# Perceiver block on one core: stack rows eight partitions apart, the last key unit moved forward, value matmuls of one head in four column groups, TensorE's batches written out

### What is the reference?

```python
H = 16
dh = D // H                                   # D = 256
Qp = Q @ Wq + bq                              # Q: (8, 64, 256)
Kp = K @ Wk + bk                              # K: (8, 1601, 256)
Vp = Kp @ Wv + bv
Qh, Kh, Vh = (heads of Qp, Kp, Vp)
scores = jnp.einsum('bhqd,bhkd->bhqk', Qh, Kh) / math.sqrt(dh)
attn = jax.nn.softmax(scores, axis=-1)
Oh = Qh + jnp.einsum('bhqk,bhkd->bhqd', attn, Vh)
```

### What does the change do?

- `kst`, `qst` and `qb` have 128 partitions instead of 99 and 96. Slot rows stand at partitions 2 + slot + 8d (before: slot + 6d), the three rows for the maximum at partitions 0, 1 and 32 (before: 96 to 98); the rest is zeroed once at the start, on VectorE, GpSimd and ScalarE. Contraction is over all 128 rows. The maximum's rows are transposed and copied in two pieces.
- In `between_batches`, four score or value units instead of all that remain stand before the last `k` unit; the rest follows it.
- A value matmul treats one head (17 weight columns, 64 moving columns), four heads in the column groups at 0, 32, 64 and 96, where one treated two heads (34 weight columns, 128 moving), in two groups. `osb` is 512 columns wide and copied in one piece, its transposes are two instead of four. Bank 7 is zeroed once at the start.
- TensorE's batches are written out by a Python loop instead of a hardware loop over batches 1 to 7.

```diff
-        kst = ab("kst", [KR, H, SK], BF16)
-        qst = ab("qst", [KR, H, T], BF16)
-        qb = ab("qb", [QR, H, SQ], BF16)
+        kst = ab("kst", [P, H, SK + SK % 2], BF16)
+        qst = ab("qst", [P, H, T], BF16)
+        qb = ab("qb", [P, H, SQ], BF16)
...
-                elif unit_ != ("k", NKP - 1):
+                else:
                     at = EARLY + 4 * (n - early)
                     order += scores[at:at + 4]
-                else:
-                    order += scores[EARLY + 4 * (n - early):]
                 order.append(unit_)
-            return order
+            return order + scores[EARLY + 4 * (len(keys_) - early):]
...
-                        sp.dma_start(kst[slot:QR:6, g * HG + a * 4:g * HG + a * 4 + 4, :],
+                        sp.dma_start(kst[ROW + slot:P:GAP, g * HG + a * 4:g * HG + a * 4 + 4, 0:SK],
                                      k_scr[part, g * P + a * 64:g * P + a * 64 + 64, :].rearrange("(h d) n -> d h n", d=DH)
                                      ).then_inc(l_kst[2 * g + a], 16)
...
-                        act.activation(qst[QR:KR, n * HG:(n + 1) * HG, bass.ds(i * SQ, SQ)],
-                                       bank[0][:, 0:HG * SQ // 2].bitcast(BF16)[0:3, :]
-                                       .rearrange("p (h q) -> p h q", q=SQ), ACT.Copy).then_inc(s_mrow, 1)
+                        for r, m in ((0, ROW), (LOW, 1)):
+                            act.activation(qst[r:r + m, n * HG:(n + 1) * HG, bass.ds(i * SQ, SQ)],
+                                           bank[0][:, 0:HG * SQ // 2].bitcast(BF16)[r:r + m, :]
+                                           .rearrange("p (h q) -> p h q", q=SQ), ACT.Copy).then_inc(s_mrow, 1)
...
-                        for half in range(2):
-                            r = 64 * half
-                            act.activation(osb[r:r + 2 * VW, :], bkO[r:r + 2 * VW, :], ACT.Copy
-                                           ).then_inc(s_ocp, 1)
-
+                        act.activation(osb[:, :], bkO[:, 0:H // 4 * SQ], ACT.Copy).then_inc(s_ocp, 1)
+
+            act.wait_ge(s_const, 3)
+            act.activation(qst[:, :, :].rearrange("p h t -> p (h t)").bitcast(F32).rearrange("p (a b) -> p a b", b=P),
+                           ident[:, :].unsqueeze(1).broadcast_to([P, H * T // 2 // P, P]), ACT.Copy, scale=0.0
+                           ).then_inc(s_qzero, 1)
...
                         for j, t, place in unit(u):
-                            jj = g * NPJ + j
-                            r = 64 * (jj % 2)
-                            mm = pe.matmul(bkO[r:r + 2 * VW, (jj // 2) * P:(jj // 2 + 1) * P],
-                                           vaug[0:keys(t), t, 2 * jj:2 * jj + 2, :].rearrange("p h v -> p (h v)"),
-                                           prob[0:keys(t), n % RP, place * P:(place + 1) * P],
-                                           start=(t == 0 and jj < 2), stop=(t == KT - 1),
-                                           skip_group_check=True)
+                            for e in range(2):
+                                h = g * HG + 2 * j + e
+                                r = 32 * (h % 4)
+                                mm = pe.matmul(bkO[r:r + VW, (h // 4) * SQ:(h // 4 + 1) * SQ], vaug[0:keys(t), t, h, :],
+                                               prob[0:keys(t), n % RP, place * P + e * SQ:place * P + (e + 1) * SQ],
+                                               start=(t == 0 and h < 4), stop=(t == KT - 1), skip_group_check=True)
                         mm.then_inc(s_pv, 1)
...
-            over_batches(ET.PE, lambda i, first: body(i, first, batch_order(first)))
+            for i in range(NB):
+                body(i, i == 0, batch_order(i == 0))
...
+            dve.memset(kst[:, 0:HG, :].rearrange("p h n -> p (h n)").bitcast(F32), 0.0).then_inc(s_kzero, 1)
...
+            dve.memset(bkO[:, :], 0.0).then_inc(s_oz, 1)
```

More of the change, by code:

```diff
@@ L49, in perceiver_kernel @@
     NKP = 2 * NC
-    QR = 6 * DH
-    KR = QR + 3
+    PARTS = 6
+    GAP = P // DH
+    ROW = 2
+    LOW = 32
+    assert ROW + PARTS == GAP and LOW % GAP == 0
     VW = DH + 1
@@ L183, in perceiver_kernel @@
         vaug = ab("vaug", [P, KT, H, VW])
-        osb = ab("osb", [P, H // 4 * P])
+        osb = ab("osb", [P, H // 4 * SQ])
         prob = ab("prob", [P, RP, CH * P])
@@ L189, in perceiver_kernel @@
         mpt = ab("mpt", [P, NPJ, 4], BF16)
-        rec = ab("rec", [P, H // 4, 2])
+        rec = ab("rec", [P, H // 8, 4])
         attn.close()
@@ L231, in perceiver_kernel @@
         s_ones = sem("s_ones")
+        s_kzero = sem("s_kzero")
+        s_qzero = sem("s_qzero")
         s_kones = sem("s_kones")
@@ L287, in perceiver_kernel @@
         s_ocp = sem("s_ocp")
+        s_oz = sem("s_oz")
         s_otr = sem("s_otr")
@@ L1016, in _ @@
             sp.dma_start(bqc[:, :], bq.rearrange("(k p) -> p k", p=P), allow_slow_non_contiguous=True).then_inc(l_w, 16)
-            sp.wait_ge(s_kones, 1)
-            sp.dma_start(kst[QR:KR, 1:H, :], kst[QR:KR, 0:1, :].broadcast_to([KR - QR, H - 1, SK])
-                         ).then_inc(l_kones, 16)
             for n, vec in enumerate((bq, bv, bo, g0, b0, g1, b1)):
@@ L1053, in stack_keys @@
                     for slot, part in enumerate((0, 0, 0, 1, 1, 2)):
-                        sp.dma_start(kst[slot:QR:6, g * HG + a * 4:g * HG + a * 4 + 4, :],
+                        sp.dma_start(kst[ROW + slot:P:GAP, g * HG + a * 4:g * HG + a * 4 + 4, 0:SK],
                                      k_scr[part, g * P + a * 64:g * P + a * 64 + 64, :].rearrange("(h d) n -> d h n", d=DH)
                                      ).then_inc(l_kst[2 * g + a], 16)
+            sp.wait_ge(s_kzero, 2)
+            sp.wait_ge(s_kones, 2)
+            for r, n in ((0, ROW), (LOW, 1)):
+                sp.dma_start(kst[r:r + n, 1:H, 0:SK], kst[r:r + n, 0:1, 0:SK].broadcast_to([n, H - 1, SK])
+                             ).then_inc(l_kones, 16)
             sp.wait_ge(s_qparts, 1)
@@ L1063, in _ @@
             sp.wait_ge(l_qw, 48)
+            sp.wait_ge(s_qzero, 1)
             for slot, part in enumerate((0, 1, 2, 0, 1, 0)):
-                sp.dma_start(qst[slot:QR:6, :, :],
+                sp.dma_start(qst[ROW + slot:P:GAP, :, :],
                              q_scr[part].rearrange("(h d) t -> d h t", d=DH)).then_inc(l_qst, 16)
@@ L1087, in _ @@
             pool.wait_ge(s_const, 4)
-            pool.memset(kst[QR:KR, 0, :], 1.0).then_inc(s_kones, 1)
-            pool.wait_ge(s_kones, 1)
+            pool.memset(kst[:, HG:H, :].rearrange("p h n -> p (h n)").bitcast(F32), 0.0).then_inc(s_kzero, 1)
+            pool.wait_ge(s_kzero, 2)
+            for r, n in ((0, ROW), (LOW, 1)):
+                pool.memset(kst[r:r + n, 0, :], 1.0).then_inc(s_kones, 1)
+            pool.wait_ge(s_kones, 2)
             pool.wait_ge(s_half, 1)
@@ L1095, in batch_queries @@
             def batch_queries(i):
-                pool.tensor_copy(qb[:, :, :], qst[0:QR, :, bass.ds(i * SQ, SQ)]).then_inc(s_qb, 1)
+                pool.tensor_copy(qb[:, :, :], qst[:, :, bass.ds(i * SQ, SQ)]).then_inc(s_qb, 1)
             def body(i, first):
@@ L1116, in body @@
                     pool.memset(vaug[:, :, :, DH:VW], 1.0).then_inc(s_ones, 1)
-                    pool.memset(osb[:, :], 0.0).then_inc(s_ones, 1)
-                    pool.wait_ge(s_ones, 2)
+                    pool.wait_ge(s_ones, 1)
                 for t in range(KT):
@@ L1229, in _ @@
             act.activation(b1c[:, :], bank[4][:, P:P + E_ * FT], ACT.Copy).then_inc(s_smallc, 1)
-            act.wait_ge(s_ones, 2)
+            act.wait_ge(s_ones, 1)
             body(0, True, batch_order(True), True)
@@ L1270, in body @@
                             else:
-                                pe.wait_ge(s_mrow, 2 * i)
+                                pe.wait_ge(s_mrow, 4 * i)
                         for t in range(c * CH, min(KT, (c + 1) * CH)):
@@ L1312, in body @@
                         if u == 0:
+                            if first:
+                                pe.wait_ge(l_kones, 32)
                             pe.wait_ge(l_kst[2 * g], i * 96 + 96)
@@ L1334, in body @@
                                                qb[:, h, :],
-                                               kst[0:QR, h, key:key + w], start=True, stop=True)
+                                               kst[:, h, key:key + w], start=True, stop=True)
                         mm.then_inc(s_ms, 1)
@@ L1343, in body @@
                         else:
-                            pe.wait_ge(s_mrow, 2 * i + 1)
+                            pe.wait_ge(s_mrow, 4 * i + 2)
+                        rows_ = bank[0][:, 0:HG * SQ // 2].bitcast(BF16)
                         for j in range(NPJ):
-                            mm = pe.transpose(bank[0][:, 0:HG * SQ // 2].bitcast(BF16)[0:3, j * P:(j + 1) * P],
-                                              mpt[:, j, 0:3], identb[:, :])
```

(49 more changed lines are left out.)

### What does the profiler show before the change?

The page is one execution under the profiler, slowest core; times in us unless marked ns, Lnnn a source line. Parts: engine busy times, 40 slices in busy tenths (PEclk is TensorE's granted clock), DMA queues, the critical chain, the costliest instruction groups (busy, mean ns, idle before and its releaser), DMA issues.

```text
span 661.6 us, 15329 instructions
## 1 busy us (share of the span) xinstructions
PE 562.5 (85%) x5429; PEld 407.6 (62%) x5429; DVE 332.0 (50%) x736; ACT 297.6 (45%) x578; POOL 174.3 (26%) x241
## 2 busy tenths in 40 slices
PE   2977899889989998998999899899988455499997
PEld 2654577567757766776776677578567324256665
DVE  2645554656556465655636555553661655322221
ACT  2412565546556554655655465565535121022222
POOL 2223313512431350243135024313620100401111
PEclk9966999999999999998999999999989575589999
DMA  8688636835962682586278259607820810268882
GB/s 227 136 229 215 148 89 180 217 67 173 223 149 84 187 217 57 173 223 149 89 187 218 50 173 223 149 0 188 221 54 1 261 57 0 82 215 293 292 293 81
DMA packets 67446, 103.77 MB, mean 157 GB/s; under 512 B 7616, under 2 KB 46257, under 8 KB 67424
## 3 DMA queue, kind: packets, MB, share of 16 engines
q1 hardware_dynamic: 53312, 88.79, 50.4%
q10 hardware_dynamic: 13296, 13.12, 7.1%
q0 software_dynamic: 816, 1.58, 0.7%
HBM read 77.86 MB, written 25.59 MB: 156 GB/s over the span
## 4 chain that ended last, share of the span: by engine, by line
PE 35%; DMA 19%; issue 15%; SPq 13%; DVE 8%; POOL 8%; ACT 3%; POOLq 0%; DVEq 0%; ACTq 0%
SPq L1054 10%; PE bank L1378 8%; DMA kst<-k_parts 8%; DMA k_parts<-kp 7%; POOL kp L1109 7%; PE bank L726 5%; PE bank L745 4%; PE bank L1362 4%; PE bank L1291 3%; PE bank L1333 3%; PE bank L1273 2%; SPq L1045 2%; DMA x_sb<-in_x 1%; DVE cxT_part L1472 1%; DVE res L1483 1%
## 5 line engine op out<-in xcount | busy, mean ns | idle before, releaser
L1496 DVE TENSOR_REDUCE mx<-bank 128x1 f32<-128x512 f32 x192 | 121.7, 686 | 83.3 <-PE bank L1333 83.0
L1198 ACT ACTIVATE prob<-bank 128x512 f32<-128x512 f32 (+1 forms) x208 | 115.1, 594 | 92.3 <-PE bank L1362 91.0
L1378 PE MATMUL bank<-prob,vaug 128*34 128x128 f32 (+1 forms) x1664 | 111.0, 278 | 0.0
L1109 POOL TENSOR_TENSOR kp<-res,kp 128x512 bf16<-128x512 f32 x64 | 59.3, 927 | 173.9 <-DVE kp L1490 172.7
L1378 PEld LDWEIGHTS bank<-prob,vaug 128*34 128x34 f32 (+1 forms) x1664 | 88.8, 113 | 15.8 <-issue 9.4
L1291 PE MATMUL bank<-cxT_part,wk_part 128*128 128x512 f32 (+1 forms) x384 | 94.2, 384 | 2.9 <-DVE res L1483 2.9
L1207 ACT ACTIVATE res<-bank 128x512 f32<-128x512 f32 (+1 forms) x104 | 61.3, 597 | 64.0 <-PE bank L1307 45.4
L1125 POOL TENSOR_TENSOR vaug<-res 128x256 f32<-128x256 f32 (+1 forms) x104 | 74.3, 728 | 53.4 <-ACT res L1207 53.4
L1304 PE MATMUL bank<-wkv_parts,cxT_part 128*128 128x512 f32 (+1 forms) x208 | 83.5, 431 | 2.0 <-DVE qtok L1552 2.0
L1483 DVE SCALAR_TENSOR_TENSOR res<-bank,bkc,kp 128x512 f32<-128x512 f32 x64 | 40.5, 632 | 86.0 <-ACT kp L1183 85.9
L1333 PE MATMUL bank<-kst,qb 96*64 96x512 bf16 (+1 forms) x512 | 65.5, 355 | 20.0 <-DMA kst<-k_parts 19.6
(11 more groups left out here) (183 smaller groups left out, 530.5 us busy)
## 6 DMA issues: line engine op xcount, KB each, us to landing
kst<-k_parts SPq DMA_DIRECT2D x192, 200.1 KB, 5.3
w_sb<-in_L_ffn_W SPq DMA_DIRECT2D x18, 1024.0 KB, 5.9
cx<-in_ctx ACTq DMA_DIRECT2D x24, 512.0 KB, 4.1
k_parts<-kp SPq DMA_DIRECT2D x48, 256.0 KB, 4.3
k_parts<-kp SPq DMA_DIRECT2D x48, 144.2 KB, 4.8
qst<-q_parts SPq DMA_DIRECT2D x6, 256.0 KB, 5.1
a_slots<-empty SPq DMA_DIRECT2D x1, 1419.0 KB, 12.0
x_slots<-empty SPq DMA_DIRECT2D x1, 1408.0 KB, 6.1
```

The lines of the kernel that those rows point to most:

```text
L1109: pool.tensor_tensor(kp[2][:, g, c * CH * P:c * CH * P + w], res[:, k % RR, 0:w], kp[1][:, g, c * CH * P:c * CH * P + w], ALU.subtract).th ...
L1198: act.activation(prob[0:rows_, n % RP, :], bkS[n % 2][0:rows_, :], ACT.Exp).then_inc(s_exp, 1)
L1378: mm = pe.matmul(bkO[r:r + 2 * VW, (jj // 2) * P:(jj // 2 + 1) * P], vaug[0:keys(t), t, 2 * jj:2 * jj + 2, :].rearrange("p h v -> p (h v)" ...
L1496: dve.tensor_reduce(mx[:, g * NPJ + j, c:c + 1], bkX(n)[:, :], AX.X, ALU.max).then_inc(s_mx, 1)
```

### What were the times without the change?

| | before |
|---|---|
| median of 3 runs | 662.92 us (662.21 to 665.69) |
| profiled execution | 663.73 us |
| its span, mean granted TensorE clock | 661.6 us, 0.929 |
| TensorE matmul busy | 562.5 us (85%), 5,429 records |
| TensorE weight load busy | 407.6 us (62%), overlapping |
| VectorE, ScalarE, GpSimd busy | 332.0, 297.6, 174.3 us |
| value matmuls (L1378) | 111.0 us busy, 1,664 records |
| kst stacking DMAs | 192 of 200.1 KB, 5.3 us from issue to landing |

### Did it help?

Change in run time: +2.9%.

The changed kernel took 683.73 us (679.88 to 685.18, 4 runs) against 663.91 us for the kernel before in the same runs: a ratio of 1.0289, 95% interval 1.0233 to 1.0345. It is slower by about 19 us. Two of the eleven executions of one later kernel (old stack rows, the rest as changed), the traced one among them, ran over 1.5% above its fastest; its ratio leaves them out and its trace is not read here.

The account below looks back on a forecast made before the run. The prediction took TensorE to bound the batches. From 663 us it took 15 for the key unit and 11 for the value matmuls and added 3 for copies and start: 640 us, range 616 to 664.

Parts of the forecast that it names:

- the 26 us forecast: Whole kernel: -15 us from moving the last key unit forward and -11 us from the faster value matmuls.
- TensorE bounds the batches: Batches: TensorE busy 58.1 of 64 us, so changes to its work and waits count nearly in full; spare engines don't.
- the 12.2 us of waits for kst: TensorE's waits for kst in 340 us, 2.3 us per batch; removing them over seven batches gives about -15 us.
- The value matmuls: Value stretches: twice the records at 27 ns, 0.86 us instead of 0.97; -1.4 us a batch, -11 us over eight.
- The last key unit: Batch's key work: unit starts about 2.8 us earlier, kst's second half is written and stacked earlier; about -15 us.
- The stacking DMAs may spread better, which I count as zero: Stacking into partitions eight apart: may spread better over the DMAs; counted as zero.
- Two more copies a batch: ScalarE: two more row copies a batch, +1 us in all.
- TensorE's batches written out, the straight program: Batch ends on TensorE: no gap was seen there with the loop, so removing it counts zero.
- The start: Kernel start: zeroing qst on ScalarE ahead of the wk_part copy ends about 2 us late; +2 us.
- The strongest other way: Value records at 36 ns or more, straight program's fetching stalls TensorE a microsecond a batch: 677 us; slower given 0.13.

### Why was the prediction wrong?

It forecast 640 us, 616 to 664, faster; the kernel took 683.73 us, ratio 1.0289. The main cause of the loss is that the stack rows of kst, the stacked keys that SyncE reads back from HBM, stand eight partitions apart instead of six. With the rows six apart again and the maximum's three rows in one piece, and everything else of the change kept, the kernel took 656.36 us against 663.45 for the kernel before (0.9877); with the rows eight apart and the maximum in one piece of two rows it took 673.43 us in the same runs (1.0163). So the spacing costs 2.9%, 17 to 19 us, and the second piece of the maximum's rows a further 1.3%, about 8 us (683.73 us, 1.0289, with both).

The 44 us between forecast and time have two parts. With all the old rows and the rest of the change the kernel took 663.26 us (1.0023): none of the 26 us forecast for the value matmuls and the key unit arrived. The new rows then added 2.7%, which is 2.9 and 1.3 less 1.5 that came with zeroing, 128 contraction rows and an even row length of kst (0.9877 against 1.0023). Why these help was not tested.

- "TensorE bounds the batches": this step failed first. TensorE was 91% busy (58.1 of 64 us), but the batches were held by a ring that TensorE is only part of: the keys of a head group are written to HBM, read back stacked, then the same for the second group, TensorE waits for the last of it, does the rest of the batch and projects the next keys. It took 57.56 us a round before and 60.84 after. With about 40 us of value matmuls gone and the rows six apart it still took 57.97. So the 12.2 us of waits for kst in 340 us (2.1 a batch, not the 2.3 of the forecast) were not a cost that an earlier transfer removes with all else fixed. Work taken from TensorE turned into more waiting for kst: in the whole kernel 19.6 us before, 38.8 with rows six apart, 51.6 in the changed kernel. Behind such a wait the granted clock can fall: to 0.51 from 265.30 to 268.00 us, after 2.13 us of wait. The forecast had no term for that.
- The value matmuls were forecast at 27 ns a record, 11 us of gain. That they become faster was right and the size too small: 18 ns, 5 us a batch, 40 us of TensorE's time in all. That the gain reaches the kernel's time was wrong, by the step above. Where the ring doesn't hold, part of it shows: the kernel with rows six apart needs 207.8 us from its last batch's first key write to the end (447.10 to 654.9), the kernel before 214.4 (447.25 to 661.6). The changed kernel needs 212.9 there.
- The last key unit, the projection of the last keys of a batch, moved forward was to bring 15 us. The unit did run earlier, 9.7 us instead of 14.4 behind the last key unit of the first head group (285.01 to 294.73, before 274.11 to 288.49). But SyncE issues in order, and the second head group's six key writes stand behind twelve stacking issues. Before, these issues ended at 288.24 us and the writes began at 288.42; only the last three of the six then waited for the unit, until 291.10. The six take 3.96 us there and 2.98 where none of them waits, so about 1 us a round, 7 us in all, was the most that an earlier unit could bring. In the changed kernel the writes began at 302.05 us, 7.3 us after the unit, with nothing left to wait for, and the second stacking still started 9.63 us behind them instead of 9.35, as they landed later. This part of the change was not run alone.
- "The stacking DMAs may spread better, which I count as zero" had the wrong sign and was the costliest term. With all DMA engines busy, stacking moved 217 GB/s on average in the changed kernel and 228 in the kernel before, in stretches where next to nothing else was under way. Each half of kst is 2.46 MB, so 217 instead of 228 GB/s is 0.55 us, twice a batch, about 9 us in eight batches, by that alone. The whole cost is larger, because the second key write is issued right behind the first group's stacking and lands later too: from its last issue to the second stacking it took 6.91 us with rows eight apart and 5.26 with rows six apart (means of five rounds, one piece in both). That is 1.65 us, as much as the two rounds differ by (59.55 and 57.97 us); what the other steps differ by nearly cancels. The Trainium skill, page "SBUF — State Buffer", section "Door 1: The DMA port swizzle", has four neighbouring partitions share a port and the port repeat after 32; by that rule sixteen rows eight apart reach 8 of 16 ports and sixteen rows six apart 13 or 14, and with its 27.2 GB/s a port 8 ports carry 218 GB/s. By that rule the trace nearly agrees for rows eight apart, 211 to 218 GB/s and up to 221 in one kernel. For rows six apart the same working, an estimate, gives 354 GB/s or more, and the trace has 222 to 235: something else holds them. That the ports are the cause is argued from this match; no run tests it.
- Two more copies a batch were counted as 1 us. They stand on the path from the last scores to the next batch's transposes: TensorE waited 4.9 us for them from 150 to 490 us instead of 0.9, and without the second piece the wait was 1.1 us and the kernel 1.3% shorter.
- TensorE's batches written out, the straight program, were counted as zero. Taken alone it cost 0.6% (665.48 us against 660.73). In the changed kernel it saves: with the hardware loop put back the kernel took 708.82 us (1.0702), and the kernel before with the value matmuls alone changed, in its old loop, 702.31 us (1.0622). In the latter TensorE stood still for 3.4 us on average at each jump back, with 71 instruction packets instead of 13.
- The start was forecast 2 us later, by the zeroing, and is 1.8 us later at the first key write. The number is right by luck. Two kernels with the same zeroing had their first key write at 36.15 and 36.01 us, as the kernel before (36.15), a third at 38.02; two without zeroing had it at 35.63 and 36.84. The zeroing did put off the first transposes, 9.70 us instead of 8.60, but the next ones had caught up (13.68 against 13.93); the time was lost later, where eight transposes took 1.91 us (at 20.67) instead of 1.04 (at 20.09). Why, stays open.

The strongest other way was said to be 677 us, by 36 ns a value record and by stalls of the straight program for its instructions. The first didn't happen (18 ns), and the straight program taken alone cost 0.6%; the time came out near that number for other reasons.

Open is why the first step of the ring (write to stacking) went from 6.08 to 7.36 us in the changed kernel, when it took 6.39 and 6.47 in the two kernels with the maximum in one piece, and why the twelve stacking issues of the first head group take 7.9 to 9.5 us instead of 7.6 from batch 2 on in the kernels with the new value matmuls. With rows six apart this put the second write 1.4 us later in the round (9.18 instead of 7.78 behind the first stacking) and used up what the other steps gave back. In two rounds that were looked at one issue of the twelve took 1.35 and 1.57 us instead of 0.59. More instruction packets go with it; no run tells them from TensorE's changed timing.

### What carries over to other kernels?

Before pricing work taken from a busy engine, follow one round of a repeated batch through the queue that feeds it: write, read back, wait, produce. If the round's length is the sum of those steps, only a shorter step or a round with fewer of them moves the time, and an earlier producer helps only if the queue issues its transfer earlier too. Choose the spacing of a stacking transfer's destination rows by the rate at which they land, and measure that rate alone; 5% of rate cost 2.9% of this kernel's time, as the transfer issued behind it came late as well. And when a looped batch grows, look at the instruction packets and at the gap behind the jump: the loop that was free here cost 4.1%, about 27 us, once its body was longer.

### What did the runs show of the hardware?

- Fp32 matmuls of 64 columns with 17 weight columns, spread over four column groups, came at 18 ns a record; 128 columns with 34 weight columns on two groups at 61 ns.
- Sixteen-row transfers of 3,202-byte rows land at 211 to 218 GB/s with rows eight partitions apart and at 222 to 235 with rows six apart, all DMA engines busy in both.
- A key write whose last issue came behind twelve such transfers let the next stacking start after 6.91 us on average with rows eight apart and after 5.26 us with rows six apart.
- A hardware loop on TensorE whose body grew by 206 matmul records a batch went from 13 instruction packets in the whole run to 71 and stood 3.3 us at the jump. The shorter loop moved no instruction packet from 150 to 450 us and stood 0.2 us.
- Behind a wait of 2.13 us for a transfer TensorE's granted clock fell from 1.00 to 0.51 (265.30 to 268.00 us), and sixteen score records took 0.94 us instead of 0.57.
